# One skewed round trip per tile, heads interleaved: relative attention with a mixture of experts on eight cores

## The chip, the cores and the metric

The program runs on the 8 cores of one Trainium2 chip. Each core works on its own eighth of the batch (8 of 64 sequences, 512 rows of 128 numbers), and no core speaks to another. The time is the device time in microseconds (us) of the slowest core. Two runs of the kernel before stand at 63.17 and 62.67 us, with a median of 62.92 us. Each core has a matrix engine (PE, TensorE), a vector engine (DVE), an activation engine (ACT), GpSimd (POOL), and a queue engine (SP) that here does nothing but issue transfers. The matrix engine runs at one of two clock levels that the chip grants, 1.2 or 2.4 GHz; the profile gives them as 0.50 and 1.00.

## The reference

```python
def left_shift(x):                       # x: [b, h, t, 2s] scores against positions
    L = x.shape[-2]; M = x.shape[-1] - L
    flat = x.reshape(x.shape[:-2] + (-1,))
    i = jnp.arange(L)[:, None]; j = jnp.arange(M)[None, :]
    out = flat[..., 2 * L - 1 + i * (M + L - 1) + j]
    keep = j - i <= M - L
    return jnp.where(keep, out, 0)

ac = jnp.einsum('bhtd,bhsd->bhts', qh + b_u[None, :, None, :], kh)
bd = left_shift(jnp.einsum('bhtd,hmd->bhtm', qh + b_v[None, :, None, :], ph))
scores = jnp.where(mask, (ac + bd) / math.sqrt(D_K), -inf)
out = einsum('bhts,bhsd->bthd', softmax(scores), vh).reshape(b, t, 128) @ w_o
x = x + out                              # q = layernorm(x), k = v = context
# then: x + expert(layernorm(x)), where a row goes to the one expert of 8 with the
# largest gate: gelu(x @ W1[e] + b1[e]) @ W2[e] + b2[e]
```

There are 16 heads of 8 numbers, 64 queries and 64 keys in a sequence, and 8 experts of 128 hidden units. With 64 queries and 64 keys, `keep` leaves the lower triangle: key j of query i takes a term of `bd` only where j is not larger than i, and the term is the product with position 63 - i + j of the reversed table. Above the diagonal the term is zero.

## The kernel before, in words

The 512 rows of a core are 4 **tiles** of 128 rows (two sequences each, 64 queries of one on partitions 0 to 63 and of the other on 64 to 127). A tile has two **units**: unit u is tile u // 2 with heads 0 to 7 (u even) or 8 to 15 (u odd). So there are 8 units.

**The round trip.** The product with the positions is made for each unit by PE ("G", line 500): 128 rows by 8 heads by 64 distances. DVE multiplies it by a 0/1 table that clears what is out of reach and writes it to SBUF as `g_sb` ("gm", line 374), one head behind the other, 64 consecutive numbers each; 16 zeros stand behind the 512 (`GROW = W + 16`). SP stores the unit to DRAM as 128 rows of 2112 bytes ("store", line 217) and reads it back with a row step of `GROW - 1` elements ("shift", line 225), two transfers of 64 partitions per unit, so that row i comes back shifted by i. What comes back is `bd`.

**The scores.** PE makes the content scores of a unit ("S", lines 515 and 522: the mask first, then eight small products) in PSUM banks 0, 1 (even units) or 2, 3 (odd units). DVE adds `bd` head by head, takes each head's maximum on the way, and writes `sc` ("add", line 392: 8 instructions of 128 by 64, each with a short one behind it that reads the maximum out). POOL subtracts the maximum ("sub", line 284), ACT takes the exponential ("exp", 330), PE transposes ("T", 537), ACT copies to SBUF ("pT", 333), and PE makes denominators and weighted values ("PV", 550 and 556). "S" of unit u waits until the add of unit u - 2 has released its banks. The units 0 and 1 wait for the last two "gm" instead, since their banks held G.

**Behind them**, for each tile: reciprocal and product on DVE ("rden" 396, "att" 399), the output projection ("proj"), residual ("x1", 404), second layer norm (its root on POOL), transposition ("x2T"), gate, the choice of the expert ("top", "key", "first", "oh"), its transpose, the first expert product ("U", 586, eight experts in two halves), bias and selection ("pick", 594), gelu, the second product ("Y", 606 and 608), and the sum ("y", 439) that SP stores. "U" of units 0 and 1 waits for 7 of the 8 adds.

**Order.** Each engine walks through a list written out by hand (`PE_ORDER`, `DVE_ORDER`, `ACT_ORDER`, `POOL_ORDER`, `SP_ORDER`); every item waits on semaphores for what it needs, and items never overtake each other on an engine. "warm" in `PE_ORDER` is a number of matmuls of zeros on an empty bank, whose result nobody reads. At the start, the first layer norm reads `x_ln`, which holds pairs of rows of x; x is loaded a second time as `x_in` for the residual, late in `SP_ORDER`.

Of the kernel before, what the change touches and what calls it, by code (L numbers as in the profile page):

```python
# [49 lines left out]
]  # L50
DVE_ORDER = [
    ("stats1", 0), ("ln1", 0), ("stats1", 1), ("pblk", 0), ("ln1", 1), ("gm", 0), ("gm", 1), ("gm", 2), ("gm", 3),
    ("any", 0), ("gm", 4), ("gm", 5), ("gm", 6), ("gm", 7), ("add", 0), ("add", 1), ("add", 2), ("add", 3),
    ("add", 4), ("rden", 0), ("att", 0), ("add", 5), ("x1", 0), ("bn2", 0), ("aggr2", 0), ("rden", 1), ("ln2", 0),
    ("att", 1), ("add", 6), ("x1", 1), ("top", 0), ("add", 7), ("bn2", 1), ("key", 0), ("aggr2", 1), ("first", 0),
    ("oh", 0), ("ln2", 1), ("rden", 2), ("att", 2), ("top", 1), ("key", 1), ("x1", 2), ("bn2", 2), ("aggr2", 2),
    ("first", 1), ("oh", 1), ("ln2", 2), ("rden", 3), ("att", 3), ("top", 2), ("key", 2), ("x1", 3), ("first", 2),
    ("oh", 2), ("bn2", 3), ("aggr2", 3), ("y", 0), ("ln2", 3), ("top", 3), ("key", 3), ("y", 1), ("first", 3),
    ("oh", 3), ("y", 2), ("y", 3),
]  # L60
# [615 lines left out]
```

## Time and profile before

| what | value |
|---|---|
| runs | 63.17, 62.67 us; median 62.92 |
| profiled execution, its own time | 63.17 us |
| its span, first to last instruction, slowest core (core 0) | 61.4 us |
| spans of the 8 cores | 59.8 to 61.4 us |
| mean granted clock of PE | 0.914 to 0.917 |
| busy: PE, DVE, ACT, POOL | 53.0, 33.9, 24.3, 23.6 us |
| moved by DMA | 7.08 MB in 4952 packets |
| queue of SP | 4656 packets, 6.71 MB |

The device time is 1.8 us longer than the span of the slowest core, which is what lies around the first and the last instruction. PE is busy for 86% of the span, but a share of busy time is an average over stages: the profile's row of granted clock shows that for about a sixth of the span PE had half its rate, and a matmul in that stretch takes nearly twice as long. So the stretches have to be read one by one. Times in the rows count from the first instruction of the core shown, core 0.

### The profile page before, as it was taken

The numbers are of one execution on the slowest core, as the hardware profiler recorded it, in microseconds if no ns is written. First come the engines' busy times: TensorE is split into PE (matmuls) and PEld (weight loads), VectorE is DVE, ScalarE is ACT, GpSimd is POOL, SyncE is SP. The second block draws the span as 40 slices with busy tenths as digits, with TensorE's granted clock in tenths as the row PEclk, the third lists the DMA queues.
The fourth block names the chain that finished last, engine by engine and source line by source line (L and its number), as shares of the span: only waits on it lengthen the run. The fifth ranks groups of instructions, "written<-read, shape, count | busy, mean of one in ns | idle before, by whom it ended". The sixth has DMA issues, their size and how long they took to land.

```text
span 61.4 us, 1645 instructions; the slowest of 8 cores (59.8 to 61.4 us)
## 1 busy us (share of the span) xinstructions
PE 53.0 (86%) x582; PEld 37.7 (61%) x582; DVE 33.9 (55%) x206; ACT 24.3 (40%) x47; POOL 23.6 (38%) x36
## 2 busy tenths in 40 slices
PE   3999769994894439999999989999999999999950
PEld 1233523571432015648667669779999999999930
DVE  0056728598854296516885999978658612300110
ACT  0900251789200404490372544479752045035300
POOL 6943589889904238433309034710300300000000
PEclk9999999999998555555899999999999999999999
DMA  0868500969889948779999700000000010010101
GB/s 0 188 140 240 177 0 0 344 231 173 107 248 321 243 99 254 143 117 339 261 271 192 286 29 0 16 5 0 0 0 11 0 43 0 0 43 0 44 9 43
DMA packets 4952, 7.08 MB, mean 115 GB/s; under 512 B 752, under 2 KB 2512, under 8 KB 4944
## 3 DMA queue, kind: packets, MB, share of 16 engines
q1 hardware_dynamic: 4656, 6.71, 42.1%
q10 hardware_dynamic: 288, 0.27, 1.3%
q8 instruction: 5, 0.08, 0.5%
q14 instruction: 3, 0.02, 0.1%
HBM read 4.55 MB, written 2.42 MB: 114 GB/s over the span
## 4 chain that ended last, share of the span: by engine, by line
PE 75%; DMA 9%; DVE 4%; SPq 3%; issue 2%; ACT 2%; POOL 0%; DVEq 0%; POOLq 0%
PE ps L606 12%; PE ps L586 12%; DMA bd<-shifted_rows 9%; PE ps L453 9%; PE ps L537 9%; PE ps L522 6%; PE ps L550 5%; PE ps L556 4%; PE ps L500 3%; PE ps L594 3%; SPq L225 3%; PE ps L515 2%; DVE sc L392 2%; PE ps L562 2%; PE ps L482 2%
## 5 line engine op out<-in xcount | busy, mean ns | idle before, releaser
L284 POOL TENSOR_TENSOR sc<-sc,top_s 128x512 f32<-128x512 f32 x8 | 8.4, 1044 | 13.3 <-DVE top_s L392 13.3
L392 DVE CUSTOM_DVE_ANT_0 sc<-ps,bd 128x64 f32<-128x64 f32 x64 | 9.9, 220 | 5.5 <-PE ps L522 3.9
L330 ACT ACTIVATE sc<-sc 128x512 f32<-128x512 f32 x8 | 4.9, 627 | 10.4 <-POOL sc L284 10.4
L606 PE MATMUL ps<-w,hm 128*128 128x128 f32 x64 | 8.4, 281 | 0.0
L586 PE MATMUL ps<-x2T,w 128*128 128x128 f32 x64 | 8.3, 279 | 0.0
L606 PEld LDWEIGHTS ps<-w,hm 128*128 128x128 f32 x64 | 7.8, 192 | 0.0
L586 PEld LDWEIGHTS ps<-x2T,w 128*128 128x128 f32 x64 | 7.6, 192 | 0.0
L374 DVE TENSOR_TENSOR g_sb<-ps,po 128x512 f32<-128x512 f32 x8 | 5.2, 687 | 2.6 <-PE ps L500 2.6
L522 PE MATMUL ps<-kblk,qu 32*64 32x256 f32 x64 | 6.7, 496 | 0.0
L333 ACT ACTIVATE probT<-ps 128x512 f32<-128x512 f32 x8 | 4.8, 595 | 4.3 <-PE ps L537 4.3
L453 PE MATMUL ps<-warm 128*128 128x512 bf16 x14 | 5.6, 585 | 1.0 <-POOL warm L233 1.0
L537 PE MATMUL ps<-fr,sc 128*128 128x128 f32 x32 | 5.9, 330 | 0.0
L343 ACT ACTIVATE hm<-ps 128x512 f32<-128x512 f32 x8 | 4.8, 596 | 1.9 <-PE ps L594 1.9
L500 PE MATMUL ps<-pblk,qv 32*128 32x256 f32 x32 | 4.2, 423 | 1.4 <-DVE g_sb L374 0.9
L289 POOL TENSOR_TENSOR rstd<-vare,mhalf 128x1 f32<-128x1 f32 x4 | 2.2, 558 | 8.1 <-DVE vare L413 8.1
L392 DVE DVE_READ_ACCUMULATOR2_ANT top_s<- 128x1 f32 x64 | 5.3, 83 | 0.0
L537 PEld LDWEIGHTS ps<-fr,sc 128*128 128x128 f32 x32 | 4.4, 171 | 1.4 <-issue 1.3
L515 PE MATMUL ps<-mask_neg,query_of 64*128 64x256 bf16 x16 | 2.5, 304 | 3.0 <-DVE top_s L392 2.7
L396 DVE RECIPROCAL rden<-ps 128x128 f32<-128x128 f32 x4 | 3.8, 956 | 2.0 <-PE ps L556 2.0
L439 DVE TENSOR_TENSOR y<-ps,x 128x128 f32<-128x128 f32 x4 | 1.2, 290 | 6.2 <-PE ps L608 6.2
L453 PEld LDWEIGHTS ps<-warm 128*128 128x128 bf16 x14 | 1.9, 141 | 4.2 <-issue 3.2
L515 PEld LDWEIGHTS ps<-mask_neg,query_of 64*128 64x128 bf16 x16 | 0.9, 95 | 5.7 <-issue 5.6
(80 smaller groups left out, 77.2 us busy)
## 6 DMA issues: line engine op xcount, KB each, us to landing
shifted_rows<-g_sb SPq DMA_DIRECT2D x8, 264.0 KB, 3.2
bd<-shifted_rows SPq DMA_DIRECT2D x16, 128.0 KB, 4.2
w<-in_w SPq DMA_DIRECT2D x2, 512.0 KB, 5.5
k_in<-in_kin SPq DMA_DIRECT2D x1, 320.0 KB, 5.6
x_ln<-in_x SPq DMA_DIRECT2D x2, 128.0 KB, 3.6
x_in<-in_x SPq DMA_DIRECT2D x1, 256.0 KB, 4.6
out<-y SPq DMA_DIRECT2D x4, 64.0 KB, 1.6
lt<-in_late SPq DMA_DIRECT2D x1, 176.0 KB, 5.1
```

The costliest lines, as they stand in the source:

```text
L284: pool.tensor_tensor(sc[:, u, :, :], sc[:, u, :, :], top_s[:, u, :].unsqueeze(2).broadcast_to([128, HU, T]), ALU.subtract)\
L330: act.activation(sc[:, u, :, :], sc[:, u, :, :], ACT.Exp, scale=SCALE).then_inc(S["prob"], 1)
L333: act.activation(probT[:, u, :, :], turn_ps[u % 2].rearrange("p (q t) -> p q t", q=4), ACT.Copy)\
L343: act.activation(hm[:, u // 2, 4 * (u % 2):4 * (u % 2) + 4, :].rearrange("p e t -> p (e t)"), hid_ps[u % 4], ACT.Gelu).then_inc(S["hm"], 1)
L374: dve.tensor_tensor(g_sb[:, u, 0:W].rearrange("p (g h c) -> p g h c", g=2, h=HG), g_ps[u % 2].rearrange("p g (h c) -> p g h c", h=HG), rea ...
L392: dve.tensor_tensor_reduce(sc[:, u, h, :], bank[:, at:at + T], bd[:, u, T * h:T * h + T], 1.0, -3.0e38, ALU.add, ALU.max, top_s[:, u, h:h ...
L453: pe.matmul(warm_ps, warm[:], warm[:].unsqueeze(1).broadcast_to([128, 4, 128]), start=True, stop=True)
L500: last = pe.matmul(ps[:, g, 0:W // 2], qv[rows, 128 * t:128 * t + 128], pblk[rows, :, :].rearrange("p h c -> p (h c)"), start=True, stop=True)
L522: last = pe.matmul(ps[64 * bp:64 * bp + 64, g, 0:W // 2], qu[rows, T * b:T * b + T], kblk[rows, b, :, :].rearrange("p h j -> p (h j)"), st ...
L537: last = pe.transpose(turn_ps[u % 2][:, 128 * q:128 * q + 128], flat[:, 128 * q:128 * q + 128], ident)
L586: pe.matmul(hid_ps[u % 4][:, 128 * e:128 * e + 128], w1[:, at:at + D], x2T[:, t, :], start=(e == 0), stop=False, skip_group_check=True)
L606: last = pe.matmul(y_ps[t % 2], hm[:, t, e, :], w2[:, e * D:(e + 1) * D], start=(e == 0), stop=False)
```

## The change

The product with the positions is laid out with all 16 heads of a distance beside each other: `g_sb` has one row of 64 x 16 numbers per query and tile (64 bytes for each distance), with 16 zeros behind it. A whole tile is stored in one transfer (128 rows of 4160 bytes), so there are 4 stores instead of 8. It comes back in four transfers of 32 partitions: the first 32 queries of each sequence get only keys 0 to 31 (half rows, 2048 bytes), the other 32 all keys (4096 bytes). The part of `bd` that isn't read any more is set to zero: for one sequence by DVE, as its first instruction, for the other by POOL, between "bias" and "block". "gm" now writes with a step of 64 bytes between neighbouring numbers of a head, and "add" reads `bd` with that step. x is loaded once, as `x_in`, in two halves, and serves the first layer norm and the residual. The loads of the expert weights move: `w1` ahead of all stores, `w2` ahead of the last shift. The lists of the five engines are written anew, with matmuls of zeros between real ones ("warm" 1, 2 and 1 between the "G"; "fill6" 13, 3 and 2 around the first "S"; "fill7" 2 ahead of "proj" 0) and 11 instead of 14 at the start.

```diff
-GROW = W + 16
+HALF = T // 2
+ROW = H * T
+GROW = ROW + H
...
 PE_ORDER = [
-    ("warm", 14), ("xT", 0), ("pos", 0), ("q", 0), ("G", 0), ("G", 1), ("k", 0), ("G", 2), ("xT", 1), ("G", 3),
...
+    ("warm", 11), ("xT", 0), ("pos", 0), ("q", 0), ("warm", 1), ("G", 0), ("xT", 1), ("G", 1), ("q", 1), ("G", 2),
+    ("G", 3), ("warm", 2), ("G", 4), ("warm", 1), ("G", 5), ("v", 0), ("G", 6), ("G", 7), ("k", 0), ("fill6", 13),
+    ("S", 0), ("S", 1), ("fill6", 3), ("S", 2), ("fill6", 2), ("S", 3), ("T", 0), ("S", 4), ("T", 1), ("S", 5),
+    ("T", 2), ("PV", 0), ("S", 6), ("T", 3), ("fill7", 2), ("proj", 0), ("T", 4), ("S", 7), ("PV", 1), ("T", 5),
+    ("x2T", 0), ("U", 0), ("proj", 1), ("gate", 0), ("T", 6), ("PV", 2), ("U", 1), ("ohT", 0), ("T", 7), ("x2T", 1),
...
-    g_dram = nc.dram_tensor("shifted_rows", (NU, 128, GROW), F32, kind="Internal").ap()
+    g_dram = nc.dram_tensor("shifted_rows", (NT, 128, GROW), F32, kind="Internal").ap()
...
-            sp.dma_start(x_ln[:, 0, :, :], x_pair[0]).then_inc(S["x_ln0"], 16)
-            sp.dma_start(x_ln[:, 1, :, :], x_pair[1]).then_inc(S["x_ln1"], 16)
+            sp.dma_start(x_in[:, 0:2, :], x_t[:, 0:2, :]).then_inc(S["x_in0"], 16)
+            sp.dma_start(x_in[:, 2:4, :], x_t[:, 2:4, :]).then_inc(S["x_in1"], 16)
...
-                first, last = UNITS[n]
-                if what == "store":
-                    sp.wait_ge(S["gm"], last)
+                elif what == "store":
+                    sp.wait_ge(S["gm"], 2 * (n + 1))
                     sp.wait_ge(S["zero_g"], 1)
-                    sp.dma_start(g_dram[first:last].rearrange("u p c -> p u c"), g_sb[:, first:last, :])\
-                      .then_inc(S[f"g_out{first}"], 16)
+                    sp.dma_start(g_dram[n], g_sb[:, n, :]).then_inc(S[f"g_out{n}"], 16)
                 elif what == "shift":
-                    sp.wait_ge(S[f"g_out{first}"], 16)
-                    for bp in range(2):
-                        rows = g_dram[first:last, 64 * bp:64 * bp + 64, 0:W]
-                        skew = bass.AP(rows.tensor, rows.offset + T - 1,
-                                       [[GROW - 1, T], [128 * GROW, last - first], [1, W]])
-                        sp.dma_start(bd[64 * bp:64 * bp + 64, first:last, :], skew).then_inc(S[f"bd{first}"], 16)
+
+                    sp.wait_ge(S[f"g_out{n}"], 16)
+                    for i0, keys in ((0, HALF), (HALF, T)):
+                        for bp in range(2):
+                            p0 = T * bp + i0
+                            rows = g_dram[n, p0:p0 + HALF, 0:keys * H]
+                            skew = bass.AP(rows.tensor, rows.offset + (T - 1 - i0) * H,
+                                           [[GROW - H, HALF], [1, keys * H]])
+                            sp.dma_start(bd[p0:p0 + HALF, n, 0:keys, :].rearrange("p j h -> p (j h)"), skew)\
+                              .then_inc(S[f"bd{n}"], 16)
...
+                if what == "zero":
+                    pool.memset(bd[0:HALF, :, HALF:T, :], 0.0).then_inc(S["zero_bd"], 1)
...
-                    act.activation(xT[:, 256 * n:256 * n + 256].rearrange("k (p r) -> k r p", r=2),
-                                   xT_ps[n].rearrange("k (r p) -> k r p", r=2), ACT.Copy).then_inc(S["xT"], 1)
+                    act.activation(xT[:, 256 * n:256 * n + 256], xT_ps[n], ACT.Copy).then_inc(S["xT"], 1)
...
+                if what == "zero":
+                    dve.memset(bd[T:T + HALF, :, HALF:T, :], 0.0).then_inc(S["zero_bd"], 1)
...
-                    dve.tensor_tensor(g_sb[:, u, 0:W].rearrange("p (g h c) -> p g h c", g=2, h=HG),
+                    t, hh = divmod(u, 2)
+                    heads = g_sb[:, t, 0:ROW].rearrange("p (c g h) -> p g h c", h=HG, g=4)[:, 2 * hh:2 * hh + 2, :, :]
+                    dve.tensor_tensor(heads,
...
-                    dve.wait_ge(S[f"bd{group}"], 32)
+                    t, hh = divmod(u, 2)
+                    dve.wait_ge(S[f"bd{t}"], 64)
+                    dve.wait_ge(S["zero_bd"], 2)
                     for h in range(HU):
...
-                        dve.tensor_tensor_reduce(sc[:, u, h, :], bank[:, at:at + T], bd[:, u, T * h:T * h + T], 1.0, -3.0e38,
+                        dve.tensor_tensor_reduce(sc[:, u, h, :], bank[:, at:at + T], bd[:, t, :, HU * hh + h], 1.0, -3.0e38,
                                                  ALU.add, ALU.max, top_s[:, u, h:h + 1]).then_inc(S["top_s"], 1)
```

Two places show what the lists do to the order. The first is SP's queue between the loads at the start and the last shift. Before (a store is `shifted_rows<-g_sb`, half a shift `bd<-shifted_rows`):

```order
L217 DMA shifted_rows<-g_sb 128x528 x4
L225 DMA bd<-shifted_rows 64x512 x4
L217 DMA shifted_rows<-g_sb 128x528
L225 DMA bd<-shifted_rows 64x512 x2
L217 DMA shifted_rows<-g_sb 128x528
L225 DMA bd<-shifted_rows 64x512 x4
```

And of the change, from the load of `w1` on:

```order
L210 DMA w<-in_w 128x1024
L214 DMA shifted_rows<-g_sb 128x1040 x3
L224 DMA bd<-shifted_rows 32x512 x2
L224 DMA bd<-shifted_rows 32x1024 x2
L224 DMA bd<-shifted_rows 32x512 x2
L224 DMA bd<-shifted_rows 32x1024 x2
L214 DMA shifted_rows<-g_sb 128x1040
```

The first shift stood behind four stores of one unit each; now it stands behind three stores of two units each, and a whole tile's shift is four issues.

The second place is PE from the last "G" to the first transpose of `sc`. Before (L500 is "G", L515 with L522 one "S", L537 x8 are "T" 0 and 1):

```order
L500 MATMUL ps<-pblk,qv 128x256 x8
L515 MATMUL ps<-mask_neg,query_of 128x256 x2
L522 MATMUL ps<-kblk,qu 64x256 x4
L515 MATMUL ps<-mask_neg,query_of 128x256 x2
L522 MATMUL ps<-kblk,qu 64x256 x4
L515 MATMUL ps<-mask_neg,query_of 128x256 x2
L522 MATMUL ps<-kblk,qu 64x256 x4
L515 MATMUL ps<-mask_neg,query_of 128x256 x2
L522 MATMUL ps<-kblk,qu 64x256 x4
L537 MATMUL ps<-fr,sc 128x128 x8
```

And of the change (L506 is "G", L488 "k", L463 "fill6", L521 with L528 one "S", L543 "T" 0):

```order
L506 MATMUL ps<-pblk,qv 128x256 x4
L488 MATMUL ps<-k_in 128x512
L463 MATMUL ps<-warm 128x512 x13
L521 MATMUL ps<-mask_neg,query_of 128x256 x2
L528 MATMUL ps<-kblk,qu 64x256 x4
L521 MATMUL ps<-mask_neg,query_of 128x256 x2
L528 MATMUL ps<-kblk,qu 64x256 x4
L463 MATMUL ps<-warm 128x512 x3
L521 MATMUL ps<-mask_neg,query_of 128x256 x2
L528 MATMUL ps<-kblk,qu 64x256 x4
L463 MATMUL ps<-warm 128x512 x2
```

"k" now stands behind the last "G", and matmuls of zeros stand between "k" and the first "S" and ahead of "S" 2 and "S" 3; behind the last of them "S" 3 and then "T" 0 follow, and one "S" alternates with one "T".

## Rows read from the trace of the kernel before

**Rows 1.** The page: granted clock of PE in 40 slices of the span, in tenths.

```profile
PEclk9999999999998555555899999999999999999999
```

**Rows 2.** Chain of waits that ended last: start us, us, what.

```profile
0.98 5.59 PE ps L453 x14
...
6.57 0.23 PE ps L468 x2
...
14.99 5.67 DMA bd<-shifted_rows
...
22.95 1.06 PE ps L522 x8
24.01 1.90 PE ps L537 x8
...
30.27 0.59 PE ps L522 x8
...
33.67 1.02 PE ps L537 x8
```

**Rows 3.** Stretches: times, length, busy of PE, PEld, DVE, ACT, POOL, clock, DMA.

```profile
17.00:19.50 2.50, 1.71 (x22) 0.63 (x20) 1.53 (x17) 0.00 (x0) 0.25 (x1) 1.00 0.96 290
19.50:22.55 3.05, 1.16 (x10) 0.33 (x9) 1.47 (x19) 0.63 (x1) 0.86 (x2) 0.50 0.83 201
22.55:29.70 7.15, 7.14 (x79) 4.62 (x80) 4.02 (x49) 2.86 (x5) 4.08 (x4) 0.50 0.87 214
29.70:36.58 6.88, 6.54 (x101) 4.27 (x100) 5.66 (x42) 3.71 (x7) 1.91 (x4) 1.00 0.75 207
36.58:59.10 22.52, 22.47 (x285) 21.15 (x285) 11.36 (x57) 9.70 (x20) 3.45 (x5) 1.00 0.04 11
```

**Rows 4.** Timeline of SP's queue: start us, us, issues merged.

```profile
10.01 3.12 SPq L217 DMA_DIRECT2D shifted_rows<-g_sb  x4
13.18 2.42 SPq L225 DMA_DIRECT2D bd<-shifted_rows  x4
```

**Rows 5.** The page, DMA issues: count, KB each, median us from issue to landing.

```profile
shifted_rows<-g_sb SPq DMA_DIRECT2D x8, 264.0 KB, 3.2
```

**Rows 6.** Tile bd: its shifts from issue to landing.

```profile
DMA to landing us min/median/max: 2.9/4.2/5.7
```

**Rows 7.** Timeline of DVE: start us, us, what, what ended the idle time.

```profile
3.44 0.49 DVE L353 BATCH_NORM_STATS2 stats<-x_ln 128x6 f32<-128x128 f32 x2 [3.44 <-DMA x_ln<-in_x]
...
5.18 0.60 DVE L364 TENSOR_SCALAR xn<-x_ln,mv,rstd 128x128 f32<-128x128 f32 x2 [0.83 <-POOL rstd L244]
...
9.29 1.29 DVE L374 TENSOR_TENSOR g_sb<-ps,po 128x512 f32<-128x512 f32 x2 [1.25 <-PE ps L500]
...
13.13 1.00 DVE L385 TENSOR_TENSOR any_key<-any_key 128x1 f32<-128x1 f32 x1
...
17.92 0.22 DVE L392 CUSTOM_DVE_ANT_0 sc<-ps,bd 128x64 f32<-128x64 f32 x1 [0.63 <-DMA bd<-shifted_rows]
...
19.08 0.08 DVE L392 DVE_READ_ACCUMULATOR2_ANT top_s<- 128x1 f32 x1
```

**Rows 8.** Groups by shape: count, busy us, mean ns of one, idle before.

```profile
L284 POOL TENSOR_TENSOR sc<-sc,top_s 128x512 f32<-128x512 f32 x8 | 8.4, 1044 | 13.3 <-DVE top_s L392 13.3
L330 ACT ACTIVATE sc<-sc 128x512 f32<-128x512 f32 x8 | 4.9, 627 | 10.4 <-POOL sc L284 10.4
L333 ACT ACTIVATE probT<-ps 128x512 f32<-128x512 f32 x8 | 4.8, 595 | 4.3 <-PE ps L537 4.3
L396 DVE RECIPROCAL rden<-ps 128x128 f32<-128x128 f32 x4 | 3.8, 956 | 2.0 <-PE ps L556 2.0
L399 DVE TENSOR_TENSOR attT<-ps,rden 128x128 f32<-128x128 f32 x4 | 1.2, 289 | 0.1
L337 ACT ACTIVATE x2T<-ps 128x128 f32<-128x128 f32 x4 | 1.1, 276 | 1.7 <-PE ps L567 1.6
L303 ACT ACTIVATE xT<-ps 128x256 f32<-128x256 f32 x2 | 0.8, 400 | 4.0 <-PE ps L468 4.0
```

More of the change, by code:

```diff
@@ L50 @@
+    ("Y", 3), ("U", 5), ("x2T", 3), ("pick", 4), ("gate", 3), ("pick", 5), ("U", 6), ("Y", 4), ("ohT", 3), ("U", 7),
+    ("pick", 6), ("Y", 5), ("pick", 7), ("Y", 6), ("Y", 7),
 ]
 DVE_ORDER = [
-    ("stats1", 0), ("ln1", 0), ("stats1", 1), ("pblk", 0), ("ln1", 1), ("gm", 0), ("gm", 1), ("gm", 2), ("gm", 3),
-    ("any", 0), ("gm", 4), ("gm", 5), ("gm", 6), ("gm", 7), ("add", 0), ("add", 1), ("add", 2), ("add", 3),
-    ("add", 4), ("rden", 0), ("att", 0), ("add", 5), ("x1", 0), ("bn2", 0), ("aggr2", 0), ("rden", 1), ("ln2", 0),
@@ L55 @@
[L55 to L59, printed above, removed]
+    ("zero", 0), ("stats1", 0), ("ln1", 0), ("stats1", 1), ("pblk", 0), ("ln1", 1), ("gm", 0), ("gm", 1),
@@ new lines @@
+    ("any", 0), ("gm", 2), ("gm", 3), ("gm", 4), ("gm", 5), ("gm", 6), ("gm", 7), ("add", 0), ("add", 1),
+    ("add", 2), ("add", 3), ("add", 4), ("add", 5), ("rden", 0), ("att", 0), ("x1", 0), ("bn2", 0), ("aggr2", 0),
+    ("add", 6), ("ln2", 0), ("rden", 1), ("att", 1), ("add", 7), ("x1", 1), ("top", 0), ("key", 0), ("bn2", 1),
+    ("first", 0), ("oh", 0), ("aggr2", 1), ("rden", 2), ("ln2", 1), ("att", 2), ("x1", 2), ("bn2", 2), ("aggr2", 2),
+    ("ln2", 2), ("top", 1), ("key", 1), ("first", 1), ("oh", 1), ("rden", 3), ("att", 3), ("y", 0), ("x1", 3),
@@ L72 @@
+    ("sub", 2), ("sub", 3), ("sub", 4), ("sub", 5), ("root2", 0), ("sub", 6), ("sub", 7), ("root2", 1),
+    ("root2", 2), ("root2", 3),
 ]
 SP_ORDER = [
-    ("store", 0), ("store", 1), ("store", 2), ("store", 3), ("shift", 0), ("shift", 1), ("store", 4), ("shift", 2),
-    ("store", 5), ("shift", 3), ("shift", 4), ("store", 6), ("shift", 5), ("load", 0), ("store", 7), ("shift", 6),
-    ("load", 1), ("shift", 7), ("load", 2),
+    ("load", 0), ("store", 0), ("store", 1), ("store", 2), ("shift", 0), ("shift", 1), ("store", 3), ("shift", 2),
@@ L77 @@
+    ("load", 1), ("shift", 3),
 ]
@@ L114, in xattn_moe_kernel @@
         w2 = sb("w2", [128, E * D])
-        x_ln = sb("x_ln", [128, 2, 2, D])
         x_in = sb("x_in", [128, NT, D])
@@ L186, in xattn_moe_kernel @@
         warm_ps = ps[:, 7, :]
-        names = """x_ln0 x_ln1 x_in front posn k_in late mask_in b12_in w1_in w2_in out
-            warm zero_val zero_g zero_oh mhalf mask_f mask_neg query_of ident_h any
+        names = """x_in0 x_in1 front posn k_in late mask_in b12_in w1_in w2_in out
+            warm zero_val zero_g zero_oh zero_bd mhalf mask_f mask_neg query_of ident_h any
             part_hi rest_1 part_mid rest_2 b_parts pick
@@ L193, in xattn_moe_kernel @@
             x2T_ps x2T gate top key first onehot ohT_ps ohT U hm Y y""".split()
-        names += [f"{what}{u}" for what in ("g_out", "bd") for u in range(NU)]
+        names += [f"{what}{u}" for what in ("g_out", "bd") for u in range(NT)]
         S = {n: ctx.enter_context(nc.semaphore("s_" + n)) for n in names}
```

43 lines of the change are left out of this document (20 added, 23 removed), and 6 rows, old and new, of the table PE_ORDER.

## The prediction

> **What bounds the kernel now.** I read the granted clock first, then the chain of waits, then PE by stretches, then the two queues that feed that place (SP's and DVE's timelines). The clock stands at 8 or 5 tenths in eight of the 40 slices of 1.54 us, from about 20 to 31 us [rows 1]. The chain of waits is PE's own work at the start (zeros to 6.57 us), then a shift that takes 5.67 us to land, and from "S" 3 on, at 22.55 us, almost nothing but PE [rows 2]. The stretches say it in numbers [rows 3]: from 17 to 22.55 us PE has 2.9 of 5.5 us to do; inside that, at 19.5 us, the clock falls to 0.50 (1.2 GHz). From 22.55 to 29.7 us PE is busy for 7.14 of 7.15 us, at 0.50; then come 6.5 us of work at 1.00, and from "U" 0 on (36.58) 22.5 us in which PE has no gap. The same "S" half takes 1.06 us in the slow stretch and 0.59 later, the same two "T" 1.90 and 1.02 [rows 2]. So two things bound the kernel: waiting for `bd` up to 22.5 us, and a PE chain to 59.1 us of which 7.15 us run at half rate, which is 3.6 us of loss. The DMA queues are busy by 0.75 to 0.96 up to 36.58 us and almost empty behind it [rows 3].
>
> **The sum** is made on core 0's own timeline, against its 61.4 us of span; the profiled execution took 63.17 us (1.8 us around the span), 0.25 above the median of 62.92 us.
>
> *Start.* 14 matmuls of zeros take 5.59 us, 0.40 each [rows 2]; 11 end at about 5.4 instead of 6.57. "xT" 0 then waits for the layer norm, which ends at 5.78 [rows 7], so it can start some 0.6 us earlier. DVE's memset of `bd` (4 x 512 numbers on each of 32 partitions) is new: 220 ns for 64 numbers [rows 7] and 289 for 128 [rows 8] give 1.08 ns for a number, so 2.2 us, in front of the statistics, where DVE is idle until 3.44 us [rows 7]. If it begins no later than PE does (0.98 us [rows 2]) it ends by 3.2 us and costs nothing. If x were there at once, it would cost all of its time. x comes in pieces of 512 instead of 1024 bytes; no row has that price alone, so I bound it by nothing and by 0.6 us (the whole gain of the start) and take 0. One matmul of zeros (0.2 us at full rate) stands ahead of "G" 0, so I take 0.5 us as gained there. The second load of x goes; it was behind the first tiles' shifts and nobody waited for it.
>
> *gm.* The first two run at 9.29 to 10.58 us [rows 7], now about 8.8 to 10.1. Then "any" (its longest instruction takes 1.00 us [rows 7], its two short ones some 0.2 each, as an instruction of 64 numbers does) sits in front of "gm" 2 instead of "gm" 4. At 0.65 us each the last ones end at about 12.1 ("gm" 2), 12.8, 13.4, 14.1 ("gm" 5) and 15.4. With consecutive numbers the price per "gm" would be today's; the 64-byte step is the open point, taken at zero here and priced in rival A.
>
> *SP.* Store 0 goes out at 10.1, store 1 at 12.8, store 2 at 14.1. Before, a store needs 3.2 us to land [rows 5]; one of twice the bytes some 4, so store 0 is there by 14.1 and costs no wait of its own: shift 0 waits for its turn behind store 2 instead. Its four issues take 0.6 us each [rows 4]: 14.7 to 17.1, the last begins at 16.5. Landing takes 2.9, 4.2 or 5.7 us (least, median, most [rows 6]). I take 3.9, a little under the median, since half rows bring 384 KB instead of 512 and the first transfer of each pair is short: `bd` of units 0 and 1 stands at **20.4 us**. Before, unit 0's was there at 17.9 and unit 1's at 20.66. Unit 0 becomes 2.5 us later, unit 1 equal. Next: shift 1's issues run 17.1 to 19.5, landing at about 22.9; store 3 at 19.5; shift 2 lands at about 26, shift 3 (behind `w2`) at about 29.
>
> *PE until then.* "k" moves behind "G" 7 (14.8 us). ACT then builds `kblk` in four copies of 0.6 us, from 15.9 to 18.3; 13 zeros (0.2 us each at full rate) fill this hole to 18.7, and "S" 0 and 1 (0.8 us each) are done at 19.5 and 20.3. They hide under the landing. If `bd` came at once, "S" 0 would be the bound, 0.9 us earlier than I take.
>
> *First adds.* A unit's eight adds take 1.2 us [rows 7]. Add 0 ends at 21.6, add 1 at 22.8, which frees the banks for "S" 3 at 22.8, against 22.55 before. So up to here the merged round trip gains **nothing** (I book 0.25 us of loss).
>
> *The stretch to "U" 0.* PE's work between these two points is 7.14 us at half rate and 6.54 at full [rows 3]: 10.1 us at full rate. The lists add two "fill7", 0.4 us. From 14.8 to 22.8 us PE is now idle once, 0.9 us ahead of "S" 2, where it idled 2.7 of 5.5 us before; so I take the clock to stay at 1.00. PE alone would reach "U" 0 at 22.8 + 10.5 = 33.3 us. Beside it DVE: adds 2 to 6 are five times 1.2, add 2 not before 22.9; with the reciprocal (0.96), the product (0.29 [rows 8]) and four more of the product's length (x1, statistics), some 1.1 us, add 6 ends at 22.9 + 6.0 + 2.35 = 31.3, or 0.7 us later if bd 2 is late. ln2, transpose and copy (0.29, 0.13 and 0.28 [rows 8]) give 32.7. POOL (1.04 us per unit) and ACT (0.63 + 0.60 [rows 8]) keep a shorter pitch than DVE. POOL's share of the zeroing lies in a hole: "block" ended at 17 us, even 4 x 512 numbers at the 2.0 ns of its subtraction (1044 ns for 512 [rows 8]) make it 21.1, and "sub" 0 is due at 21.6. PE is last by a little: "U" 0 at 33.4, against 36.58.
>
> *From there on* the same PE work follows, 22.5 us [rows 3], a few tenths more for "proj" 1 and "gate" 0, now behind "U" 0: PE ends at 56.2 instead of 59.1. With the last sum, the store and what lies around: 63.17 - 2.9 = **60.2 us**. That is the clock's 3.6 us less 0.4 of zeros and 0.25 of later adds. The bounds of the landing (2.9 and 5.7) move this by -0.9, where "S" 0 bounds, and +1.8; x's 0.6 us lies inside. Own range of this case: 59.0 to 62.0.
>
> **Rival A, the 64-byte step costs time (slower).** No row has a DVE instruction with such a step, on either side of it. Nearest is ACT's copy of xT, which writes with a step of 8 bytes: 400 ns for 256 numbers, where 276 (128) and 595 (512) for consecutive ones give 382 [rows 8]. That is 5% and speaks for a cheap step, but 8 bytes isn't 64. The bounds are nothing and a second cycle for each number (1.08 ns): 0.55 us for each "gm" and for each unit's adds, 16 of them, 8.8 us of DVE. Worked out with the second: store 2 moves from 14.1 to 17.4 (six "gm"), `bd` 0 lands at 23.7, add 1 ends at 27.2 with 1.75 us a unit; adds 2 to 6 and the rest take 8.75 + 2.35 + 0.7, so "U" 0 comes at about 39.0, 2.4 us later than before, and the end is 65.6 us. DVE is then last everywhere. The break-even is where "U" 0 falls on 36.6: a little under three fifths of the second cycle, about 0.31 us per "gm" and unit. Here the Trainium skill (SBUF — State Buffer, section Door 1: The DMA port swizzle) has a rule against this change: each access that crosses to a new line of 16 bytes pays a penalty, so up to 4 fp32 of step are free, and 16 aren't. By it the sum would be this rival's, or part of it. The Trainium skill's VectorE: DVE Perf Modes (Mode 1×) calls the plain mode one that works with any stride, which would leave the forecast. No run here shows either. Chance 0.22 for a price that makes it slower; 0.15 for half of it (0.27 us each, end about 62.6).
>
> **Rival B, the clock falls all the same.** It fell at 19.5 us after a stretch with 1.7 of 2.5 us busy. Now there is one wait ahead of "S" 2, and a longer one if `bd` is late, since the 13 zeros can't stretch. Then the 10.5 us to "U" 0 begin at half rate; if 7.15 us of time run so as before, 3.6 us come back on: 63.8 at most, about 63.0 since DVE's pace covers part. Against it speaks that real work and zeros fill the time from 14.8 to 20.9. Chance 0.13.
>
> **The numbers.** Forecast case 0.50, A 0.22, half of A 0.15, B 0.13. Predicted 60.2 us. The range goes from 58.8 (a little below the early landing) to 64.0 (B, half of A and the cheaper part of A); some 0.15 lies above it and 0.04 below. A measurement of this kernel tells about 2% from no change, so faster means under 61.7 us, slower above 64.2. Faster: the forecast case but for its late landings (0.46), a fifth of half-A (0.03), and B where the slow stretch is short (0.03): 0.52. Slower: 0.17, of A 0.15 and of B 0.02. Same: 0.31.
>
> **What would show it.** In the profile after: "gm" at 0.69 us and the add of a head at 220 ns (more is rival A, directly); the clock row without 5s from 20 to 30 us; the first add at about 20.4 us; "U" 0 at about 33.4; the end of PE at 56.2. The forecast is wrong first of all if DVE's two strided instructions are longer, then if the first add comes after 22 us, or if PE waits for DVE between "S" 3 and "U" 0 by more than a few tenths.

## The result: 10% slower

The changed kernel takes **69.61 us** (median of 14 runs, 68.85 to 71.11), the kernel before beside it 63.32 (12 runs, 62.15 to 66.82). The ratio is **1.108, 95% interval 1.093 to 1.123**: slower, where 60.2 us and "faster" had been forecast. All 14 runs lie above all 12. A ratio, here and below, leaves disturbed runs out of both sides, but a low clock stays in this one, since all 14 runs of the changed kernel have a core with one (as 26 of the 28 runs above 65 us have among 62 of the kernel before that were taken beside the experiments).

The profile after, spans by core (us from first to last instruction, mean granted clock of TensorE):

```profile
core 0: 62.5 us, clock 1.000
core 1: 62.0 us, clock 1.000
core 2: 61.5 us, clock 1.000
core 3: 67.1 us, clock 0.898
core 4: 61.0 us, clock 1.000
core 5: 66.3 us, clock 0.897
core 6: 66.6 us, clock 0.897
core 7: 61.4 us, clock 1.000
```

Five cores keep the full clock and take 61.0 to 62.5 us; three lose it for a while (below, such a core is called fallen, and the moment its granted clock goes from 1.00 to 0.50 a fall) and take 66.3 to 67.1. The time is that of the slowest. From the page after (slowest core, 3): the clock in 40 slices of 1.68 us, against [rows 1]; then groups of section 5 and the transfers of section 6, against [rows 5, 8]:

```profile
PEclk9999975555555799999999999999999999999999
...
L398 DVE CUSTOM_DVE_ANT_0 sc<-ps,bd 128x64 f32<-128x64 f32 x64 | 11.7, 254 | 3.5 <-PE ps L528 3.5
...
L379 DVE TENSOR_TENSOR g_sb<-ps,po 128x512 f32<-128x512 f32 x8 | 7.9, 1020 | 6.0 <-PE ps L506 6.0
...
shifted_rows<-g_sb SPq DMA_DIRECT2D x4, 520.0 KB, 3.3
...
bd<-shifted_rows SPq DMA_DIRECT2D x8, 128.0 KB, 3.3
```

Three things are to be seen. The stretch of 5s from 20 to 31 us is gone, as forecast, but a new one stands between 9 and 22.6 us. Both strided instructions of VectorE are longer: the product ("gm") 1020 ns, and the add of a head 254 where it had 220 [rows 7]. A store of twice the bytes lands in 3.3 us, as the single one did (3.2, [rows 5]).

Where the clock falls, core 3 beside core 4 of the same execution (PE's timeline: start, us, what, idle before):

```profile
0.99 4.85 PE L459 MATMUL ps<-warm 128*128 128x512 bf16 x11 [0.99 <-POOL warm L233]
6.76 0.44 PE L474 MATMUL ps<-fr,xn 128*128 128x128 f32 x2 [0.92 <-DVE xn L367]
...
8.93 1.11 PE L506 MATMUL ps<-pblk,qv 32*128 32x256 f32 x4 [0.35 <-ACT qv L309]
9.98 0.69 PE L474 MATMUL ps<-fr,xn 128*128 128x128 f32 x2
```

```profile
0.99 4.88 PE L459 MATMUL ps<-warm 128*128 128x512 bf16 x11 [0.99 <-POOL warm L233]
5.97 0.63 PE L474 MATMUL ps<-fr,xn 128*128 128x128 f32 x2
...
8.34 0.70 PE L506 MATMUL ps<-pblk,qv 32*128 32x256 f32 x4 [0.35 <-ACT qv L309]
...
17.13 2.97 PE L463 MATMUL ps<-warm 128*128 128x512 bf16 x13
20.03 0.28 PE L521 MATMUL ps<-mask_neg,query_of 64*128 64x256 bf16 x2
```

In core 3 x came later: 11 zeros ended at 5.84 us, PE stood 0.92 us and some shorter waits, and from "G" 0 on everything takes 1.5 times as long or more (1.11 for 0.70, 0.69 for 0.45). The late x doesn't decide it, though: cores 5 and 7 ran their 11 zeros in 4.88 us each and then waited 0.34 and 0.32 us, and only core 5 fell. The stretches of core 3 (length, busy of PE, PEld, DVE, ACT, POOL, clock, DMA), against [rows 3]:

```profile
10.00:12.00 2.00, 2.00 (x9) 1.02 (x8) 1.16 (x2) 0.38 (x1) 1.78 (x4) 0.50 0.00 0
12.00:16.00 4.00, 3.88 (x16) 1.55 (x16) 3.08 (x6) 0.47 (x1) 3.66 (x6) 0.50 0.34 133
16.00:20.00 4.00, 4.00 (x41) 2.40 (x37) 2.11 (x3) 0.00 (x0) 3.34 (x2) 0.50 0.32 133
```

PE is full at 0.50 (1.2 GHz), VectorE waits for it, and "S" 0 comes at 25.3 to 25.8 us in the three cores, against 20.0 to 20.4 in the others. "U" 0 comes at 40.4 to 40.9, against 35.1 to 36.6 in the others and 34.6 to 36.4 before.

### The profile page after: what moved, and what is told of

Same layout as the page of the kernel before. It is cut to its first block, busy times and chain, and to the rows that moved or that the text cites. A ratio compares the mean times of both kernels' runs of the same rounds, so it can differ in the third digit from the quotient of the medians.

```text
span 67.1 us, 1680 instructions; the slowest of 8 cores (61.0 to 67.1 us)
## 1 busy us (share of the span) xinstructions
PE 60.6 (90%) x603; PEld 39.8 (59%) x603; DVE 38.3 (57%) x207; ACT 24.6 (37%) x47; POOL 25.2 (38%) x37
## 4 chain that ended last, share of the span: by engine, by line
PE 72%; DVE 12%; issue 6%; POOL 4%; ACT 2%; POOLq 0%
PE ps L612 11%; PE ps L506 11%; PE ps L592 10%; DVE sc L398 6%; PE ps L528 5%; PE ps L463 5%; PE ps L543 4%; POOL val L234 3%; PE ps L494 3%; PE ps L484 3%; PE ps L556 3%; PE ps L488 3%; PE ps L600 2%; PE ps L521 2%; PE ps L459 2%
## 5 line engine op out<-in xcount | busy, mean ns | idle before, releaser
L398 DVE CUSTOM_DVE_ANT_0 sc<-ps,bd 128x64 f32<-128x64 f32 x64 | 11.7, 254 | 3.5 <-PE ps L528 3.5
L286 POOL TENSOR_TENSOR sc<-sc,top_s 128x512 f32<-128x512 f32 x8 | 8.4, 1047 | 13.7 <-DVE top_s L398 13.7
L379 DVE TENSOR_TENSOR g_sb<-ps,po 128x512 f32<-128x512 f32 x8 | 7.9, 1020 | 6.0 <-PE ps L506 6.0
L592 PE MATMUL ps<-x2T,w 128*128 128x128 f32 x64 | 9.0, 284 | 0.4 <-issue 0.4
L506 PE MATMUL ps<-pblk,qv 32*128 32x256 f32 x32 | 7.4, 701 | 0.5 <-ACT qv L309 0.3
L459 PE MATMUL ps<-warm 128*128 128x512 bf16 x15 | 6.9, 610 | 1.0 <-POOL warm L233 1.0
L528 PE MATMUL ps<-kblk,qu 32*64 32x256 f32 x64 | 5.3, 400 | 0.0
L543 PE MATMUL ps<-fr,sc 128*128 128x128 f32 x32 | 5.1, 282 | 0.0
L506 PEld LDWEIGHTS ps<-pblk,qv 32*128 32x128 f32 x32 | 3.1, 297 | 3.4 <-issue 2.4
L543 PEld LDWEIGHTS ps<-fr,sc 128*128 128x128 f32 x32 | 3.5, 143 | 1.6 <-issue 1.2
L463 PE MATMUL ps<-warm 128*128 128x512 bf16 x18 | 4.4, 380 | 0.0
```

Of the source, the lines that this page charges most:

```text
L286: pool.tensor_tensor(sc[:, u, :, :], sc[:, u, :, :], top_s[:, u, :].unsqueeze(2).broadcast_to([128, HU, T]), ALU.subtract)\
L379: dve.tensor_tensor(heads, g_ps[u % 2].rearrange("p g (h c) -> p g h c", h=HG), reach.unsqueeze(1).unsqueeze(1).broadcast_to([128, 2, HG, ...
L398: dve.tensor_tensor_reduce(sc[:, u, h, :], bank[:, at:at + T], bd[:, t, :, HU * hh + h], 1.0, -3.0e38, ALU.add, ALU.max, top_s[:, u, h:h + ...
L459: pe.matmul(warm_ps, warm[:], warm[:].unsqueeze(1).broadcast_to([128, 4, 128]), start=True, stop=True)
L463: pe.matmul(ps[:, 6, :], warm[:], warm[:].unsqueeze(1).broadcast_to([128, 4, 128]), start=True, stop=True)
L506: last = pe.matmul(ps[:, g, 0:W // 2], qv[rows, 128 * t:128 * t + 128], pblk[rows, :, :].rearrange("p h c -> p (h c)"), start=True, stop=True)
```

## The experiments

**1. Fourteen zeros again.** In the changed kernel:

```diff
-    ("warm", 11), ("xT", 0),
+    ("warm", 14), ("xT", 0),
```

> The changed kernel with 14 instead of 11 matmuls of zeros at the start, nothing else. Theory 1 (the changed kernel is slow because on some cores PE drops to 1.2 GHz at about 9 us, and that happens where the clock rises only when the zeros are over and PE has little to do from 5.8 to 9 us): with zeros up to 6.4 us or later there is more work at the start, the drop becomes rare, and the time falls by about the 5 us between the dropped and the other cores, to 64 to 65.5 us. Theory 2 (the drop comes from the sparser work behind 8 us, with k moved away and G spread out, whatever stands before it): cores drop as often as before, time 69 to 70 us.

70.09 us (6 runs, 69.04 to 70.88). No core of the profile falls at 9 us any more, but two of eight fall at 26 us and take 67.3 and 66.7 us; the others take 62.2 to 63.4. Such a core is in all six runs. The 64 to 65.5 us of theory 1 missed: the early fall was gone, and a later one took its place. Core 4, PE's timeline:

```profile
22.35 0.82 PE L463 MATMUL ps<-warm 128*128 128x512 bf16 x3
24.54 0.28 PE L521 MATMUL ps<-mask_neg,query_of 64*128 64x256 bf16 x2 [1.37 <-DVE top_s L398]
```

And core 0, which doesn't fall:

```profile
23.50 0.29 PE L521 MATMUL ps<-mask_neg,query_of 64*128 64x256 bf16 x2 [0.60 <-DVE top_s L398]
```

"S" 2 waits 1.37 us for the bank that add 0 frees, and 0.60 in core 0. In this profile and in that of experiment 7's first run, five cores fall here, behind waits of 1.24 to 1.73 us, and eleven don't, behind 0.54 to 0.98.

**2. The kernel before with 11 zeros.** The same edit in the other direction (14 to 11), in the kernel before.

> The kernel before with 11 instead of 14 zeros at the start. Theory 1 (the short start is enough for the drop): some cores drop at about 9 us, time up by 2 to 5 us, to 65 to 68 us. Theory 2 (the dense G, G, k behind it keeps the clock up, and the drop needs the new order): no drop at 9 us, and the time stays at 62.5 to 63.5 us.

67.3 us (4 runs, 65.5 to 71.57). Five of eight cores fall between 7 and 9 us. Taken over all profiles of this study: with 11 zeros at the start (the changed kernel, this one and experiment 3's first) 13 of 24 cores lose the clock before 12 us, with 14 zeros none of 112 (14 profiles). (Single cores of the kernel before do show a mean clock of 0.82 to 0.86 in other runs; when it fell there no trace says.) The shortened start suffices for the early fall, on either layout, but it doesn't say which core falls: over the three profiles the 13 fallen cores ran their zeros in 4.10 to 4.88 us and then waited 0.34 to 1.38 us, the other 11 in 3.85 to 4.88 us with waits of up to 1.65.

**3. Consecutive columns.** The 64-byte step is taken out of both instructions of VectorE; transfers and their sizes stay, the sums are then over other columns than the reference's. Once with 11 zeros, once with 14:

```diff
-heads = g_sb[:, t, 0:ROW].rearrange("p (c g h) -> p g h c", h=HG, g=4)[:, 2 * hh:2 * hh + 2, :, :]
+heads = g_sb[:, t, W * hh:W * hh + W].rearrange("p (g h c) -> p g h c", g=2, h=HG)
...
-bd[:, t, :, HU * hh + h]
+bd[:, t, :, :].rearrange("p j h -> p (j h)")[:, W * hh + T * h:W * hh + T * h + T]
```

> The changed kernel with gm writing, and add reading, each head as 64 consecutive numbers inside the same wide rows, so that the numbers are added in the wrong places; work, bytes and order are unchanged. It takes the price of the 64-byte step away and nothing else. Theory 1 (clock drop and step price are two independent costs): gm back to 0.69 us, a head's add back to 0.22 us, undropped cores end 1.5 to 2.5 us earlier (59 to 60.5 us of span), but some cores still drop, so the time is 66 to 68.5 us. Rival (the slower gm is what spreads PE's work thin and so causes the drop): no core drops, time 61 to 62.5 us.

> Both edits together: 14 zeros at the start, and consecutive instead of 64-byte steps in gm and add (sums in the wrong places). If the two costs are the whole of it, this is what the forecast was about: 60 to 62 us, faster than the kernel before. If it stays at 63 or above, a third thing is missing from the account: the order or the transfers of whole tiles.

With 11 zeros 67.88 us (4 runs), and five cores fall at 7 to 9 us: the step is not what starts the early fall. "gm" takes 689 ns and a head 220, so the step's price is 0.33 us a product and 34 ns a head. With 14 zeros the median is 67.82 (10 runs), made of two kinds: 63.16 to 63.62 in the four runs without a fallen core (ratio 1.005, 0.998 to 1.013) and 67.66 to 71.84 in the six with one. The 60 to 62 us expected missed. So with both prices gone, and even in the best runs, the change gains nothing. That was the question left: where is the forecast gain?

**4. The layout alone, and the order alone.** The changed kernel's rows, stores, whole-tile reads and loads with the lists of the kernel before; and the layout of the kernel before with the lists of the changed one (14 zeros in both). A part of PE's list shows the difference (entries cut out of longer lines):

```diff
 # the layout alone: lists of the kernel before
-    ("G", 6), ("G", 7), ("k", 0), ("fill6", 13), ("S", 0), ("S", 1), ("fill6", 3), ("S", 2), ("fill6", 2), ("S", 3),
+    ("G", 6), ("G", 7), ("S", 0), ("S", 1), ("S", 2), ("S", 3),
 # the order alone: the same two lines the other way round, on the old layout
```

> The change's rows, stores and whole-tile reads, x in pieces, but the orders of PE, ScalarE, VectorE and GpSimd of the kernel before (14 zeros at the start, none later). Theory (the layout costs VectorE 0.33 us per product and 0.24 us per unit's addition and brings nothing back): no core falls to a low clock at 9 us more often than in the kernel before; S 0 is computed at 17 to 18 us again; gm 1.0 us, additions 254 ns a head; the clock falls around 17 to 20 us as in the kernel before, and the time is 1 to 3 us above it, 64 to 66 us. Rival (the order of the work was all of the loss): within 1 us of the kernel before. Rival (the layout gains through its transfers, bd 0 sooner): 1 us or more below it.

> The rows, stores and reads of the kernel before, with the change's orders of PE, ScalarE, VectorE and GpSimd and 14 zeros at the start. Theory: gm 0.69 us and 220 ns a head; S 0 is late, 19 to 20.5 us, since it stands behind k and 13 zeros, so the first addition starts at 20 to 21 us against 17.4 to 18.9; the clock stays high from 10 to 30 us in most cores; time as that of the version with consecutive steps, 62 to 64.5 us, within 2% of the kernel before. Rival (the shorter transfers of the change matter): bd 0 comes later than S 0 and the time is 1 us or more above that, 65 us or more. Rival (the new orders gain when the layout costs nothing): 61 us or less.

The layout alone: 71.13 us, ratio 1.114 (1.097 to 1.131). The order alone: 64.28, ratio 1.008 (0.987 to 1.029). My price theory for the layout forecast 64 to 66 and missed: "S" 0 is early (17.4 to 18.3 us), but add 0 then comes at 23.0 to 24.1, PE stands still, and in all eight cores the clock falls at 17 to 20 us and stays down to 32 us or longer. Neither part gains.

In the order alone "U" 0 did come earlier (33.6 to 35.3 us, against 34.6 to 36.4 before), and that was lost again behind it: from "U" 0 to PE's end 23.3 to 25.0 us pass, where the kernel before needs 22.6 to 23.0. PE, which the prediction took to have the same work without a gap there, waits in some cores for a residual sum ("x1") of VectorE. Core 7:

```profile
37.83 0.64 PE L551 MATMUL ps<-probT,lt 128*32 128x128 f32 x16 [1.24 <-DVE x L405]
```

**5. The layout with old lists and consecutive columns.**

> The change's stores, whole-tile reads and loads with the old orders, and consecutive columns in both the product and the additions (wrong sums). Theory (a read of the whole tile is itself late, whatever VectorE costs): S 0 at 16.5 to 17.5 us, the first addition at 20 to 22 us, bound by bd 0 and not by S 0, against 17.4 to 18.9 in the kernel before; the clock falls at 17 to 20 us in all cores and stays down to 30 us or longer; 65.5 to 69 us. Rival (only the prices on VectorE made the old orders slow with the new layout): the first addition at 18 to 19 us and a time within 1.5% of the kernel before.

70.63 us (67.46 to 74.74), above the 65.5 to 69 expected; "S" 0 and the fall came when the theory said, the first addition up to 1.4 us later than its 20 to 22. The waits of VectorE between 16 and 24 us, core 1, its first reads on SP's queue, and PE and clock there (length, PE busy, clock, DMA):

```profile
DVE sc L397 <- DMA bd<-shifted_rows: 4.9, 1, 4.9
```

```profile
15.99 5.47 SPq L223 DMA_DIRECT2D bd<-shifted_rows  x8
```

```profile
17.00:20.00 3.00, 1.40 (x18) 0.88 1.02 205
20.00:23.00 3.00, 0.00 (x0) 0.50 0.84 172
```

"S" 0 is computed at 16.4 to 17.3 us and add 0 starts at 21.3 to 23.4, released by the transfer. Core by core that is 3 to 6 us later than the first add of the kernel before (17.4 to 18.9 us), without any price on VectorE. About 3 us of it are a later issue: the first read goes out at 15.7 to 16.6 us, where it was at 12.8 to 13.7 [rows 4], since a tile's store waits for two products and the reads stand behind three such stores. The rest is landing, with the DMA queues full from 17 us on. No run moved only the place of the first read in SP's list, or changed only the size of a transfer, so which of the two is to blame stays open.

**6. Holding the clock in the changed kernel.** If the fall at 26 us comes of the wait ahead of "S" 2, zeros in that wait should prevent it:

```diff
-    ("S", 0), ("S", 1), ("fill6", 3), ("S", 2),
+    ("S", 0), ("S", 1), ("fill6", 8), ("S", 2),
```

With 14 zeros at the start; then the same with the consecutive columns of experiment 3:

> The changed kernel with 14 zeros at the start and 8 instead of 3 zeros between S 1 and S 2, where PE stood still 1.3 to 1.4 us in the cores whose clock fell at 26 us. Theory (the fall at 26 us comes of this wait for VectorE's first additions): no core or one of eight falls, S 2 is at most 0.3 us later, spans 61 to 63.5 us, median time 63.5 to 65.5 us, 1 to 3% above the kernel before: what is left is the price of the 64-byte step on VectorE. Rival (the clock falls for a reason outside these waits): two or more cores fall as before and the time is 69 to 70.5 us.

> The changed kernel with 14 zeros at the start, 8 zeros between S 1 and S 2, and consecutive columns in the product and in the additions (wrong sums). Theory (what is left of the loss once no clock falls is the 64-byte step): no fallen core, spans 60 to 62 us, median 62.8 to 64 us, within 1% of the kernel before and 1.5 to 2 us below the same version with the 64-byte step. Rival (the whole-tile reads cost something of their own): 64.5 us or more.

Both came as the theory said, but for one run. With the 64-byte step 65.22 us (4 runs, 64.68 to 65.48), ratio **1.030** (1.017 to 1.043), no core below 0.999 in any run; with consecutive columns 63.40 (10 runs, nine of them 63.14 to 63.69; the tenth, 66.39, has a core at 0.947), ratio **1.002** (0.997 to 1.007). The clock row and VectorE's groups, with the step, then without:

```profile
PEclk9999999999999999999999999999999999999999
...
L398 DVE CUSTOM_DVE_ANT_0 sc<-ps,bd 128x64 f32<-128x64 f32 x64 | 11.7, 254 | 5.2 <-PE ps L528 5.2
...
L379 DVE TENSOR_TENSOR g_sb<-ps,po 128x512 f32<-128x512 f32 x8 | 7.8, 1027 | 1.7 <-PE ps L506 1.7
```

```profile
L398 DVE CUSTOM_DVE_ANT_0 sc<-ps,bd 128x64 f32<-128x64 f32 x64 | 9.7, 220 | 5.2 <-PE ps L528 5.0
...
L379 DVE TENSOR_TENSOR g_sb<-ps,po 128x512 f32<-128x512 f32 x8 | 5.3, 688 | 3.2 <-PE ps L506 3.2
```

This splits the loss. From 69.61 to 65.22, **4.4 us, was clock** lost in single cores; from 65.22 to 63.40, **1.8 us, the 64-byte step** (the ratios, each to the kernel before beside it, say the same: 1.030 and 1.002); what is left (1.002) is no difference that these runs can tell. Of the step's 8 x 0.33 + 64 x 0.034 = 4.8 us on VectorE, less than half reaches the end. The clock's share is that of both falls together: the 8 zeros were not run with the short start.

**7. One price at a time.** 14 zeros, 3 behind "S" 1; consecutive columns in the product only, then in the additions only (one of the two edits of experiment 3 each).

> The changed kernel with 14 zeros at the start and the product written with consecutive columns of a head (wrong sums); the additions still read with a 64-byte step. Theory (the additions are what PE waits for behind S 1, the products are covered): gm 0.69 us, additions 254 ns a head; S 0 0.5 us sooner or less, falls at 26 us as often as with both steps, 68.5 to 70.5 us. Rival (the product's price is what starts the falls): no fallen core in most runs, 64 us or less.

> The changed kernel with 14 zeros at the start and the additions read with consecutive columns (wrong sums); the product still written with a 64-byte step. Theory: gm 1.02 us, additions 220 ns a head; S 0 at 20 to 21 us; the wait ahead of S 2 is 0.5 us shorter, so falls at 26 us become rare: half of the runs or more without a fallen core, 63 to 65 us in those. Rival (the product's price starts the falls): a fallen core in all runs, 68.5 us or more.

With the additions strided, 69.03 us, a fallen core in all six runs (in the profile three, from 24 to 26 us on). With the product strided, 67.13: two of four runs without a fallen core (64.32, 64.88), two with (69.39, 69.80). Taken with experiments 1 and 3, all 12 runs with strided additions have a fallen core, and 8 of 14 with consecutive ones. So the additions' 34 ns a head, 0.27 us for the eight that "S" 2 waits for, make the late fall regular. They aren't needed for it, as those 8 runs show. The old layout under the same order (experiment 4) had no such core in four runs (two had a core at 0.97). There add 0 starts at 19.9 to 20.9 us, released by "S" 0; with the whole-tile reads at about 21 us and later. The later landing prolongs the same wait; that it is the cause of the remaining falls is argued from this, and no run tested it alone.

**8. Zeros in the kernel before.** Its own order, with 13 zeros where PE waits from 14 us on (3 behind "G" 5, 1 behind "G" 6, 3 behind "S" 1, 6 ahead of "S" 3); then 3 more at the start (1 behind the position product, 2 behind "q" 0).

```diff
-    ("G", 5), ("G", 6), ("G", 7), ("S", 0), ("S", 1), ("S", 2), ("S", 3), ("T", 0),
+    ("G", 5), ("fill6", 3), ("G", 6), ("fill6", 1), ("G", 7), ("S", 0), ("S", 1), ("fill6", 3), ("S", 2), ("fill6", 6),
+    ("S", 3), ("T", 0),
...
-    ("pos", 0), ("q", 0), ("G", 0),
+    ("pos", 0), ("warm", 1), ("q", 0), ("warm", 2), ("G", 0),
```

> The kernel before, with nothing but 13 zeros more, placed where PE waits from 14 us on: 3 after G 5, 1 after G 6, 3 between S 1 and S 2, 6 ahead of S 3. Theory (the fall of the clock at 17 to 20 us comes of PE standing still there, and costs some 2 us): the clock stays at 1.00 in most cores to 30 us, S 0 is as early as before since no zero stands where its operands are ready, U 0 comes at 33 to 34.5 us and the time is 60 to 62 us, 2 to 4% faster than before. Rival (the zeros stand in the way of S 3 and of the work behind it as much as the clock gives back): 62.5 to 64 us. Rival (early falls of single cores decide the slowest of eight): the best runs are 60 to 61 us and the median 63 us or more.

> As the version with 13 zeros in PE's later waits, and 3 zeros more at the start: 1 after the position product, 2 after q 0. Theory (single cores fall at about 9 us because PE stands still between the zeros of the start and G 0): fewer runs have a fallen core than in the version without them, the best run is within 0.5 us of that version's best, the median 60 to 62 us. Rival (the falls at 9 us don't hang on these waits): the share of runs over 65 us is the same in both versions.

64.23 us (62.86 to 64.55) and 65.13 (63.69 to 66.21), the kernel before 64.43 beside them: no gain from either that these runs show, and the 60 to 62 us expected missed twice. The clock did as the theory said: in the first, seven of eight cores of the profile never fall, "U" 0 comes as early as 32.2 us, and the fastest core takes 58.7 us. But the spread over the cores grew with it (58.7 to 62.7), and the slowest of eight is what is measured. In the slowest core the clock fell at 31 us. In the others, part of an early "U" 0 is lost behind it, as in experiment 4: from there to PE's end 22.7 to 24.2 us pass. Why they differ by 2 us is not settled.

**9. "S" 0 earlier in the new order, and 8 zeros on the old layout.** First, "k" between "v" and "G" 6 and 4 zeros in place of the 13 ahead of "S" 0; then experiment 6's edit. Both on the old layout with 14 zeros.

```diff
-    ("v", 0), ("G", 6), ("G", 7), ("k", 0), ("fill6", 13), ("S", 0), ("S", 1), ("fill6", 3), ("S", 2), ("fill6", 2), ("S", 3),
+    ("v", 0), ("k", 0), ("fill6", 1), ("G", 6), ("fill6", 1), ("G", 7), ("fill6", 2), ("S", 0), ("S", 1), ("fill6", 4), ("S", 2), ("fill6", 3), ("S", 3),
```

> The rows and reads of the kernel before with the change's orders and 14 zeros, but k between v and G 6, and in place of the 13 zeros ahead of S 0 one behind k, one behind G 6 and two behind G 7; 4 instead of 3 zeros behind S 1 and 3 instead of 2 ahead of S 3. Theory (S 0 behind k and 13 zeros took the gain of the new order): S 0 at 16.5 to 17.5 us, the first addition at 17.5 to 18.5 us, U 0 at 32 to 33.5 us in most cores, median 61 to 62.5 us, 1.5 to 4% faster than the kernel before. Rival (the transfers and VectorE set U 0, wherever S 0 stands): U 0 at 33.5 to 35 us and a time within 1% of the kernel before. Rival (the clock falls where S 1 to S 3 wait): a core at 0.95 or less in most runs, 64 us or more.

> The rows and reads of the kernel before, the change's orders, 14 zeros at the start and 8 instead of 3 zeros between S 1 and S 2. Theory (zeros in every wait of PE hold the clock in all cores, and cost no more than they give back against the best runs of the kernel before): no fallen core in most runs, spans 60.5 to 61.5 us, runs of 63 to 63.7 us, median 1 to 2% below the median of the kernel before, and ratio of undisturbed runs 1.00 within 1%. Rival (S 2 two us later is paid in full): 64.5 us or more in every run.

The first: 65.06 us (64.31 to 66.88), ratio 1.015 (0.997 to 1.033). "S" 0 came at 18.3 to 19.2 us and not at 17, because "k" and the zeros delayed the last "gm" to 18.1 to 19.0; "U" 0 came at 33.4 to 37.7, with two cores losing the clock behind 31 us. The theory that "S" 0's place took the gain fell in this form. The second: 64.08 us (12 runs, 63.07 to 66.38) against a median of 65.84 beside it (18 runs, 62.84 to 67.83), but a ratio of 1.003 (0.994 to 1.013). Its best runs are no faster and its bad ones fewer, which is not counted as faster here. No version beats the kernel before in its best runs.

## Why the prediction was wrong, by its own steps

- **The clock.** This is the step that failed most, in two places, each of which alone costs 4.5 to 4.9 us (67.88 us against 63.40, and 70.09 against 65.22).
- *At the start* the prediction weighed the 3 zeros less by their time alone (0.6 us earlier, 0.5 booked) and never asked what the clock does when they are missing. Measured: first products at 9.0 to 10.1 us against 8.9 to 9.9 before, so nothing gained, and three of eight cores at half rate from 9 us on, which costs each some 5 us. Experiment 3 with 11 zeros has this fall alone and takes 67.88 us. The Trainium skill (TensorE: Matmul & The Clock Gate, Part 1) says of the start that the same kernel runs through different numbers of slow matmuls from run to run. The trace agrees, over the cores of one execution: the 11 zeros took from 3.85 to 4.88 us.
- *Ahead of "S" 2* it took a wait of 0.9 us (by its own times 0.7: zeros to 20.9, add 0 to 21.6) and the clock to stay at 1.00. With 14 zeros the wait was 0.60 to 1.37 us, the two cores with the longest ones fell, and the time was 70.09 us (experiment 1). This is the place that rival B named; it had a chance of 0.13 and 3.6 us, where such a core takes 4 to 5 us longer.
- **The memset of `bd` on VectorE** was forecast at 2.2 us and hidden; it took 1.76 and was hidden.
- **The 64-byte step**, taken at zero. The price is 0.33 us for a product and 34 ns a head, 0.27 us per unit: six tenths and half of the second cycle (0.55) that bounded it. By rival A's numbers this was its half case, 2.4 us above the forecast; measured were 1.8 us. The break-even of 0.31 us doesn't follow from the rival's own terms: six "gm", two adds and five more, 13 prices, stand between 31.85 us (22.8 + 6.0 + 2.35 + 0.7) and its 39.0, so 36.6 is reached at 0.37. The measured prices, put into these terms, give 35.7 us for "U" 0, still earlier than before. Whether the true break-even lies there no run shows, since other steps moved "U" 0 too. The Trainium skill (SBUF — State Buffer, Door 1) warned of steps beyond 16 bytes. The trace agrees that a step of 64 costs, 1.02 against 0.69 us. ScalarE's write with a step of 8 bytes [rows 8] was no guide to it.
- **SP and `bd` 0.** 20.4 us was forecast; experiment 5 shows 21.3 to 23.4, and experiment 6 without the step, with the changed lists, first adds at 20.8 to 22.4. There the first read went out at 15.2 to 15.9 us (14.7 forecast), since "gm" 5 ended at 14.8 to 15.5 and not at 14.1. The rest is the landing: a value a little under the median was too short for the first tile, whose four reads meet shift 1 on full queues.
- **PE until then.** "k" was to start at 14.8 and "S" 1 to be done at 20.3. Even with consecutive columns the last product ends at 17.1 to 17.8 us (15.4 forecast), since PE and not VectorE sets that pace (idle before "gm" 3.2 us, released by PE); and the 13 zeros take 2.97 us instead of 2.6 (core 4 above). "S" 0 *began* at 19.6 to 20.3 there. So "S" 0 and the landing ended close together there, and neither hid the other by much.
- **"S" 3.** Forecast 22.8, measured 24.0 to 25.2 in cores without a fall, and 24.4 to 25.3 in experiment 6 without the step. The comparison itself was skewed too: I read core 0, the slowest, with "S" 3 at 22.55 and "U" 0 at 36.43. The other seven had 20.3 to 22.1, "U" 0 at 34.6 to 35.5, and a span of 59.8 to 60.6. About 1 us of the 2.9 forecast was that core's own lateness.
- **From "S" 3 to "U" 0** 10.6 us were forecast at the full clock; the eight cores of experiment 6 without the step took 10.7. From there on 22.5 and a few tenths were forecast, and 23.3 measured. The clock in this stretch did stay at 1.00, as forecast, in the profile of the changed kernel. So the 3.6 us of [rows 3] were given back as worked out, and paid out again by a first add about 3.5 us later than in those seven cores, by the zeros, and by the longer last stretch. Against the forecast, core 2, one of the two slowest of that profile, lost 2.4 us up to "S" 3, 0.1 up to "U" 0 and 0.5 behind it, 3.0 of the 3.2 between 60.2 and 63.40.

In sum: no gain where 2.9 us were forecast (experiment 6: 1.002), 1.8 us for the step, 4.4 us for the clock. That the stretch of half rate from 20 to 31 us would go was right; that no other would come was not.

## What to carry to other kernels

Zeros at the start don't only take time; before fewer are issued, ask in which core the clock then falls, and read every core, since the time is that of the slowest. Read the baseline on the median core as well as on the slowest, or its bad luck is booked as gain. When transfers are merged into larger ones, work out when the *first* consumer gets its data: here the first tile's data were there 3 to 6 us later than the first unit's before, and nothing behind won that back.

## What the runs showed of the hardware

- The granted clock falls core by core and not with the program: at the same instructions three of eight cores went to 0.50 and five stayed at 1.00. A fall lasted about 10 or 14 us in most cases, 3.5 us at the least and 37.5 at the most.
- What PE did before an early fall was a start of 11 zeros in 4.10 to 4.88 us and a wait of 0.34 to 1.38 us; cores that kept the clock had such starts too (core 0 of the changed kernel: 3.85 us and 1.65), so what decides between them stays open. Before a late fall it waited 1.24 to 1.73 us; up to 0.98 us in the same two profiles, and at 1.16 in one core of experiment 3, the clock stayed.
- A fall of 14 us from 9 us on costs a core about 5 us, one of 10 us from 26 us on 4 to 5 us, though PE's work in it is the same.
- A step of 64 bytes costs VectorE 0.65 ns a number in the write of the product (0.33 us over 512) and 0.53 ns in the read of an add (34 ns over 64).
- A transfer of 520 KB landed in the time of one of 264 KB (3.3 and 3.2 us).
